# Expert turns of 128 rows, results scattered to node order, and a final sum on TensorE

### What is the reference?

```python
    xn = _layernorm(x, axis=-1)
    x = x + _L0_gnn_ref(xn, edge_attr_64, L0_gnn_W, L0_gnn_A, src, dst) + _L0_mix_ref(xn[None], L0_mix_kln_weight, L0_mix_kln_bias, L0_mix_vln_weight, L0_mix_vln_bias)[0]
    x = x + _L0_ffn_ref(_layernorm(x, axis=-1)[None], L0_ffn_gate_w, L0_ffn_gate_b, L0_ffn_w1, L0_ffn_b1, L0_ffn_w2, L0_ffn_b2, L0_ffn_gamma, L0_ffn_beta)[0]
    return x
...
    def _L0_ffn_ref(x, gate_w, gate_b, w1, b1, w2, b2, gamma, beta):
...
        gate_logits = x @ gate_w + gate_b
        topk_vals, topk_idx = jax.lax.top_k(gate_logits, K)
        topk_w = jax.nn.softmax(topk_vals, axis=-1)
        h = jax.nn.relu(jnp.einsum('bsh,ehf->bsef', x, w1) + b1)
        expert_out = jnp.einsum('bsef,efh->bseh', h, w2) + b2
        sel = jnp.take_along_axis(expert_out, topk_idx[:, :, :, None], axis=2)
        moe = jnp.sum(topk_w[..., None] * sel, axis=2)
        y = x + moe
        mu = jnp.mean(y, axis=-1, keepdims=True)
        var = jnp.var(y, axis=-1, keepdims=True)
        return (y - mu) / jnp.sqrt(var + EPS) * gamma + beta
```

### What does the change do?

The zero fill of `results` goes. In `node_update` the loops are unrolled, TensorE forms `x1` of turn i+1 ahead of the logits of turn i, `x1` stays in `agg` and `h` in `h_keep`, each row of which also carries its node number and first expert; GpSimd only scatters. Expert turns hold 128 rows in place of 256, with one buffer each for loaded rows and for results; rows load on SyncE's queue, four experts' weights are held and later ones load on ScalarE's queue, and GpSimd scatters each turn's results to node order (first choices in one half of `results`, second choices in the other). `final_norm` loads the two halves contiguously, two turns of buffers, and TensorE adds `h` and the two weighted rows in PSUM (the weights as scaled identities); VectorE normalises from PSUM.

```diff
...
-XB = 256
+XB = 128
+HW = D + 2
+WR = 4
 N_TURNS = (2 * N + NX * (XB - 1)) // XB + 1
-ZERO_DMAS = 13
...
-            for z in range(ZERO_DMAS):
-                sp.dma_start(to[z], zero[:, :]).then_inc(zero_out, 16)
-            sp.wait_ge(zero_out, 16 * ZERO_DMAS)
+            sp.wait_ge(mix_in, 16 * (2 * DC + 2))
...
+def load_expert(s, engine, e):
+
+    r = e % WR
+    engine.dma_start(s.w1_sb[:, r], s.w1[e].rearrange("(c p) f -> p c f", p=P)).then_inc(s.w_in[r], 16)
+    engine.dma_start(s.w2_sb[:, r], s.w2[e].rearrange("(c p) f -> p c f", p=P)).then_inc(s.w_in[r], 16)
...
-                pool.dma_start(turn_of(s.x1, i), x1b[:, :, :]).then_inc(x1b_out, 16)
+            for i in range(TURNS):
                 pool.wait_ge(slots_ready, i + 1)
-                pool.wait_ge(h_copied, i + 2)
-                pool.tensor_tensor(scatter_spare[:, 1:2], scatter_spare[:, 0:1], scatter_spare[:, 0:1], ALU.mult).then_inc(taken, 1)
...
+                for k in range(i * G, (i + 1) * G):
+                    for j in range(2):
+                        pool.indirect_dma_start(s.sorted, bass.IndirectOffsetOnAxis(ap=index[:, j, k:k + 1], axis=0), s.h_keep[:, k, :], None).then_inc(scattered, 16)
+            pool.wait_ge(scattered, 16 * 2 * NT)
...
+            sums(0)
+            norms(0)
+            for i in range(TURNS):
+                if i + 1 < TURNS:
+                    sums(i + 1)
+                slots(i)
+                if i + 1 < TURNS:
+                    norms(i + 1)
...
+            def to_x(i):
+                for k in range(i * G, (i + 1) * G):
+                    turn_xn(k)
+                    if k > i * G:
+                        sum_x(k - 1)
+                sum_x((i + 1) * G - 1)
+
+            to_x(0)
+            for i in range(TURNS):
+                if i + 1 < TURNS:
+                    to_x(i + 1)
+                for k in range(i * G, (i + 1) * G):
+                    turn_h(k)
+                    if k > i * G:
+                        logits(k - 1)
+                logits((i + 1) * G - 1)
                 places(i)
...
+            for e in range(NX):
+                count, start = turns(sp, e)
+                with sp.Fori(0, count) as b:
+                    n = turn_of(start, b)
+                    sp.wait_ge(rows_T, n + 1)
+                    sp.wait_ge(ids_taken, n + 1)
+                    sp.dma_start(rows[:, :], s.sorted[ds(b * XB + e * XL, XB), :]).then_inc(row_in, 16)
...
+                if 1 <= e <= NX - WR:
+                    act.wait_ge(w_used, e)
+                    load_expert(s, act, e + WR - 1)
...
+            prime(pool, s, res_out)
+            for e in range(NX):
+                count, start = turns(pool, e)
+                with pool.Fori(0, count) as b:
+                    n = turn_of(start, b)
+                    pool.wait_ge(res_ready, n + 2)
+                    pool.sem_inc(res_seen, 1)
+                    pool.indirect_dma_start(s.results, bass.IndirectOffsetOnAxis(ap=place[:, 0:1], axis=0), res[:, :], None).then_inc(res_out, 16)
...
+                    pe.wait_ge(xT_ready, n + 1)
                     for f in range(FC):
-                        if q == 0:
-                            pe.wait_ge(hid_ready, n * FC + f + 1)
...
+                    transpose(n + 1)
+                    pe.wait_ge(res_ready, n + 1)
+                    for f in range(FC):
+                        pe.wait_ge(hid_ready, n * FC + f + 1)
+                        last = pe.matmul(pY[:, :], hid[:, f, :], w2[:, r, f, :], start=(f == 0), stop=(f == FC - 1))
                     last.then_inc(y_done, 1)
...
+                    take_ids(n + 1)
+                    dve.wait_ge(ids_taken, n + 2)
+                    dve.wait_ge(res_ready, n + 1)
+                    dve.scalar_tensor_tensor(second[:, :], ids[:, ds(n, 1), 1:2].rearrange("p a k -> p (a k)"), float(e), second_rows[:, :], ALU.not_equal, ALU.mult).then_inc(place_link, 1)
+                    dve.wait_ge(place_link, n + 1)
+                    dve.wait_ge(res_out, 16 * n + 16)
+                    dve.tensor_tensor(place[:, :], second[:, :], ids[:, ds(n, 1), 0:1].rearrange("p a k -> p (a k)"), ALU.add)
+                    dve.wait_ge(y_done, n + 1)
+                    dve.tensor_tensor(res[:, :], pY[:, :], b2[:, e, :], ALU.add).then_inc(res_ready, 1)
+                for k in range(e * NT // NX, (e + 1) * NT // NX):
+                    dve.tensor_tensor(x1_of(s, k), x1_of(s, k), halves(s.beta_sb[:, :]), ALU.add).then_inc(x1b_ready, 1)
+                dve.wait_ge(res_ready, start + count + 1)
                 dve.memset(done[:, :], 0.0).then_inc(w_used, 1)
...
+        DB = 8
+        res = sb("f_res", [P, 2, 2, G, D], F32)
+        by = sb("f_by", [P, DB, 2, P], F32)
...
+        def fetch(engine, i, j):
+            engine.dma_start(res[:, i % 2, j, :, :], turn_of(s.results[j * NP:(j + 1) * NP, :], i)).then_inc(res_in[i % 2][j], 16)
...
+            fetch(sp, 0, 0)
+            fetch(sp, 1, 0)
+            fetch(sp, 1, 1)
+            for i in range(TURNS):
...
                 sp.wait_ge(o_ready, (i + 1) * G)
-                sp.dma_start(x1[:, :, :], turn_of(s.x1, i)).then_inc(x1_in, 16)
-                sp.wait_ge(o_ready, (i + 2) * G)
-                sp.dma_start(turn_of(s.out, i), o[:, :, :]).then_inc(out_out, 16)
-            sp.wait_ge(out_out, 16 * (TURNS + 1))
+                sp.dma_start(turn_of(s.out, i), s.h_keep[:, i * G:(i + 1) * G, 0:D]).then_inc(out_out, 16)
+                if i + 2 < TURNS:
+                    sp.wait_ge(y_done, (i + 1) * G)
+                    for j in range(2):
+                        fetch(sp, i + 2, j)
+            sp.wait_ge(out_out, 16 * TURNS)
...
-                    for q in tiles:
-                        for e in range(2):
-                            pool.indirect_dma_start(res[:, q, e, :], None, s.results, bass.IndirectOffsetOnAxis(ap=index[:, e, q:q + 1], axis=0)).then_inc(row_in[q][e], 16)
...
+        @block.tensor
+        def _(pe):
+            for k in range(NT):
+                i, q = k // G, k % G
+                if i >= 2:
+                    pe.wait_ge(scaled, (i - 2) * G + in_bank(q))
+                pe.matmul(y_of(k), s.ident[:, :], s.h_keep[:, k, 0:D], start=True, stop=False)
+                for j in range(2):
+                    pe.wait_ge(by_ready, 2 * k + j + 1)
+                    pe.wait_ge(res_in[i % 2][j], 16 * (i // 2) + 16)
+                    last = pe.matmul(y_of(k), by[:, k % DB, j, :], res[:, i % 2, j, q, :], start=False, stop=(j == 1))
+                last.then_inc(y_done, 1)
...
+            def statistics(i):
+                for q in range(G):
+                    dve.wait_ge(y_done, i * G + in_bank(q))
+                    last = dve.bn_stats(stats[:, q, :], y_of(i * G + q))
+                link(last)
+                dve.memset(spare[:, :], 0.0)
+                for q in range(G):
+                    last = dve.bn_aggr(mv[:, i % 2, q, :], stats[:, q, :])
+                last.then_inc(mv_ready, 1)
+                dve.wait_ge(mv_ready, i + 1)
...
+            for i in range(TURNS):
+                if i + 1 < TURNS:
+                    statistics(i + 1)
+                dve.wait_ge(std_ready, i + 1)
+                link(dve.reciprocal(rstd[:, :], std[:, i % 2, :]))
                 for q in range(G):
...
+                    dve.scalar_tensor_tensor(z[:, q, :], y_of(i * G + q), mv[:, i % 2, q, 0:1], scale[:, :], ALU.subtract, ALU.mult).then_inc(scaled, 1)
                 for q in range(G):
...
+                    k = i * G + q
+                    dve.wait_ge(scaled, k + 1)
+                    dve.scalar_tensor_tensor(halves(s.h_keep[:, k, 0:D]), halves(z[:, q, :]), rstd[:, q:q + 1], x1_of(s, k), ALU.mult, ALU.add).then_inc(o_ready, 1)
+                dve.wait_ge(o_ready, (i + 1) * G)
...
```

More of the change, by code:

```diff
@@ L170, in build @@
         s.total = sb("total", [1, 1], I32)
[L171 to L179, removed]
+        s.w1_sb = sb("w1_sb", [P, WR, DC, FF], F32)
+        s.w2_sb = sb("w2_sb", [P, WR, FC, D], F32)
+        s.b1_sb = sb("b1_sb", [P, NX, FC], F32)
+        s.b2_sb = sb("b2_sb", [P, NX, D], F32)
+        s.beta_sb = sb("beta_sb", [P, D], F32)
+        s.w_in = [nc.alloc_semaphore(f"w_in{r}") for r in range(WR)]
+        s.b_in = nc.alloc_semaphore("b_in")
+        s.semaphores.append(s.b_in)
         s.semaphores += s.w_in
@@ L1217, in node_update @@
         ends = sb("u_ends", [P, NX], F32)
[L1218 to L1223, removed]
+        tail = sb("u_tail", [P, HW], F32)
@@ L1230, in node_update @@
         x_t, xn_t = tiled(s.x), tiled(s.xn)
-        turn_of = lambda a, i: a.rearrange("(i q p) d -> i p q d", q=G, p=P)[ds(i, 1)].rearrange("a p q d -> p (a q) d")
         block = ctx.enter_context(nc.Block())
-        tile = lambda a, k: a[ds(k, 1), :, :].rearrange("a p d -> p (a d)")
         def tails(engine, half):
             engine.wait_ge(counts_set, 1)
```

(218 more changed lines are left out.)

369 lines of the change are left out of this document (110 added, 259 removed).

### What does the profiler show before the change?

The page is one execution under the profiler, slowest core; times in us unless marked ns, Lnnn a source line. Parts: engine busy times, 40 slices in busy tenths (PEclk is TensorE's granted clock), DMA queues, the critical chain, the costliest instruction groups (busy, mean ns, idle before and its releaser), DMA issues. The chain is left out here.

```text
span 2381.2 us, 41709 instructions
## 1 busy us (share of the span) xinstructions
PE 1684.3 (71%) x11741; PEld 1448.5 (61%) x11742; DVE 1099.2 (46%) x3052; ACT 649.2 (27%) x1065; POOL 1305.4 (55%) x1456
## 2 busy tenths in 40 slices
PE   6956665038788778778778777588659999999200
PEld 5956665036666666666656665577648888888200
DVE  7969999863333333333333333355511111111376
ACT  2319997001111111111111111133223333333110
POOL 2427777037777777777777777167721111111585
PEclk9999998556766766676676676677779999999655
DMA  7946664023333333333333336755552232353576
GB/s 264 325 152 236 225 230 152 1 59 112 110 112 111 111 112 110 111 112 110 111 112 110 111 112 222 262 179 201 191 185 70 72 109 90 108 164 110 159 213 192
DMA packets 206867, 347.46 MB, mean 146 GB/s; under 512 B 43489, under 2 KB 130481, under 8 KB 205142
## 3 DMA queue, kind: packets, MB, share of 16 engines
q1 hardware_dynamic: 131746, 174.60, 22.1%
q0 software_dynamic: 54672, 151.20, 21.2%
q10 hardware_dynamic: 20420, 21.37, 2.7%
HBM read 270.06 MB, written 77.80 MB: 146 GB/s over the span
## 5 line engine op out<-in xcount | busy, mean ns | idle before, releaser
L1031 POOL DMA_INDIRECT g_rows<-xn_rows,srcT x784 | 746.9, 953 | 327.9 <-issue 316.6
L1140 PE MATMUL g_pA<-g_place,g_rows 128*128 128x128 f32 x3136 | 745.0, 393 | 213.8 <-DMA g_rows<-xn_rows,srcT 130.4
L1140 PEld LDWEIGHTS g_pA<-g_place,g_rows 128*128 128x128 f32 x3136 | 595.0, 272 | 363.2 <-issue 252.5
L1093 DVE TENSOR_TENSOR agg<-agg,g_pA 128x256 f32 x196 | 82.7, 422 | 588.9 <-PE g_pA L1140 588.4
L1603 POOL DMA_DIRECT2D x_rows<-rows_by_expert x122 | 65.7, 538 | 393.4 <-PE x_pT L1625 375.3
L1673 DVE TENSOR_TENSOR x_res<-x_pY,b_sb 128x256 f32<-128x256 f32 x122 | 51.8, 425 | 413.7 <-PE x_pY L1641 413.7
L1633 PE MATMUL x_pH<-x_xT,w_sb 128*128 128x256 f32 x976 | 225.8, 385 | 12.7 <-issue 11.6
L1641 PE MATMUL x_pY<-w_sb,x_hid 128*128 128x256 f32 x976 | 220.8, 379 | 0.0
L1087 DVE TENSOR_SCALAR g_place<-g_ramp,relT,alphaT 128x128 f32<-128x128 f32 x784 | 207.0, 367 | 25.6 <-issue 24.7
L1633 PEld LDWEIGHTS x_pH<-x_xT,w_sb 128*128 128x128 f32 x976 | 188.1, 193 | 41.6 <-issue 14.2
L1019 ACT ACTIVATE g_sq<-g_dev 128x256 f32<-128x256 f32 x49 | 20.4, 416 | 699.6 <-DVE g_dev L1051 699.6
(11 more groups left out here) (298 smaller groups left out, 1938.5 us busy)
## 6 DMA issues: line engine op xcount, KB each, us to landing
t_low<-low_digits SPq DMA_DIRECT2D x98, 512.0 KB, 4.4
a_attr<-in_edge_attr SPq DMA_DIRECT2D x49, 512.0 KB, 5.2
results<-g_zero SPq DMA_DIRECT2D x13, 1280.0 KB, 24.3
w_sb<-in_w SPq DMA_DIRECT2D x32, 512.0 KB, 4.4
x_rows<-rows_by_expert POOLq DMA_DIRECT2D x124, 128.0 KB, 2.3
results<-x_res SPq DMA_DIRECT2D x122, 128.0 KB
g_rows<-xn_rows,srcT POOLq DMA_INDIRECT x784, 2.8
xt<-in_x SPq DMA_DIRECT2D x49, 128.0 KB, 3.5
```

Of the source, the lines that this page charges most:

```text
L1031: pool.indirect_dma_start(rows[:, t % GU, :], None, s.xn, bass.IndirectOffsetOnAxis(ap=s.srcT[:, t:t + 1], axis=0)).then_inc(row_in[t % GU ...
L1140: last = pe.matmul(pA[n][:, c, :], rows[:, q, c * P:(c + 1) * P], place[:, q, :], start=(m == 0 and c == 0), stop=(m == WT_TILES - 1 and c ...
```

### What were the times without the change?

| what | value |
|---|---|
| median of 3 runs | 2383.87 us (2378.54 to 2385.46) |
| the profiled execution | 2382.81 us, span 2381.2 us |
| busy: TensorE, VectorE, ScalarE, GpSimd | 71%, 46%, 27%, 55% |
| `node_update`, first to last GpSimd instruction | about 1518 to 1742 us |
| `experts`, first load to last bias sum | about 1747 to 2221 us |
| `final_norm` | about 2223 to 2381 us |

### What was predicted before the run?

It took expert turns to be bound by TensorE and last-stage turns to run in series; -20, +35 and +75 sum to +90 on 2384, rounded to 2470 us, between 2395 and 2545 8 times in 10.

### What happened to the run time?

Faster: a run takes 0.87% less time than it did.

The changed kernel takes 2362.11 us (2360.63 to 2364.82, 4 runs) against 2382.67 (2378.54 to 2385.46, 4 runs): a ratio of 0.9913, 95% interval 0.99 to 0.9925. It is 20.6 us faster. The profiled execution took 2362.9 us, its span 2361.1.

A forecast was written before the change was run, and what follows sets the result against it.

The forecast's parts named there:

- -20 up to and through the node turns: Node turns and the zero fill ahead of the next stage: 15 us and 5 us saved, -20 us together.
- +35 in the expert turns: Expert stage: about 108 turns of 4.5 us take 488 us against 450 busy, waits on the result buffer mostly hidden.
- +75 in the last stage: Final stage: gathers go, but five turns in series of some 36 us, 50 ahead and 10 behind, make 240 us.
- forecast -15: Node turns: GpSimd loses its sums and store, TensorE keeps its work, so only some 15 us are saved.
- TensorE keeps its work and now waits for VectorE's expert choice: Node turns: TensorE's work stays and it waits before placing rows, limiting the gain to some 15 us.
- forecast -5: Before the next stage: 5 us saved where the zero fill held that stage back.
- four of 128 columns take 0.60, 0.15 each, not half: Expert turns: price of a TensorE pass of 128 columns, against 0.226 us for 256, giving 4.5 us a turn.
- The estimate of 108 turns: Expert stage: about 108 turns of 128 rows, estimated from 12,500 rows and 61 turns before.
- The way named to the other side: Node and last stages: TensorE at full clock, node stage 50 us shorter, about 2350 us; faster by over 0.3%: chance 0.16.

### Why was the prediction wrong?

It forecast 2470 us from three terms: -20 up to and through the node turns, +35 in the expert turns, +75 in the last stage. The kernel takes 2362.11. All three were mis-sized in the same direction, by 18, 44 and 48 us, and the sign of the whole went with them.

**The main cause of the outcome** is the front half, and in it the order of the node turns. Forming the next turn's sums ahead of this turn's logits shortened the node stage: it is 24.4 us shorter than before, and with that order alone undone the kernel took 2394.85 us, 32.7 more. Leaving the zero fill out let the node stage start sooner; with the fill put back the kernel took 2377.27, 15.2 more. The last stage gives 27 us back.

**Node turns, forecast -15, measured -24.4.** The forecast relieved GpSimd and held TensorE's part fixed; the step that failed was "TensorE keeps its work and now waits for VectorE's expert choice". It does wait longer there, 26.4 us over seven turns against 15.1 before, but its wait for the norms falls from 20.1 us to 2.6, and the same 841 recorded instructions keep it busy for 131.7 us at a granted clock of 0.75, against 159.2 at 0.70. Its idle time in the stage hardly changed (70 us, 67 before): the gain lies in the busy time. With each turn finished before the next one's sums begin, the norms cost 21.6 us again, the clock is 0.70 and TensorE is busy for 150.7 us, in a stage of 233.5. TensorE's waits for the norms and for the choice (us in total, times, longest), before and then in the changed kernel:

```profile
PE u_pT L1462 <- DVE u_h L1330: 20.1, 7, 3.2
PE u_pP L1487 <- DVE u_both L1349: 15.1, 7, 5.4
```

```profile
PE u_pTh L1441 <- DVE h_keep L1313: 2.6, 1, 2.6
PE u_pP L1456 <- DVE u_both L1336: 26.4, 7, 3.8
```

**The zero fill, forecast -5, measured -13.7.** Only the wait at the barrier was counted. In the trace before, SyncE issues the fill from 1465.28 us, while gathers were issued until 1491, and 1460 to 1518 moves 357 GB/s at a DMA share of 0.91. From the issue of the last gather to the edge stage's last VectorE operation 22.8 us pass before, 15.0 in the changed kernel and 23.0 with the fill put back. The Trainium skill, "DMA: Bandwidth & Descriptors", section "Issuing engines are not separate DMA queues", says that transfers begun by different engines run on the same sixteen DMA engines and interleave. The trace agrees: the fill on SyncE's queue cost the gathers issued by GpSimd and the work behind them those 8 us. Another 3 us of the difference are not the fill's: the last gather was issued 3.0 us earlier than before, and only 0.6 later with the fill put back.

**Expert turns, forecast +35, measured -9.** Turns of 128 rows were priced from passes of 128 columns; the step that failed is the term "four of 128 columns take 0.60, 0.15 each, not half". 0.60 is the length of the group, whose modelled end overlaps the next; by starts the same timeline, which goes on with the two rows below, gives 1785.18 - 1784.74 = 0.44 us, 0.11 each, against 0.216 for 256 columns, so half. The changed kernel's passes take 0.111 and its turns 3.81 us, not 4.5. The estimate of 108 turns was exact. The Trainium skill, "Perfetto Trace Analysis", section "Summary: the profiler window per engine type", says that TensorE's reported end is an estimate; the trace agrees, with eight second-layer passes shown as 1.97 us long and followed after 1.81.

```profile
1785.18 3.62 PE L1641 MATMUL x_pY<-w_sb,x_hid 128*128 128x256 f32 x16
1788.64 0.59 PE L1633 MATMUL x_pH<-x_xT,w_sb 128*128 128x256 f32 x2
```

108 turns of 3.81 are 411 us, 39 less than the 450 busy before, but the stage gained only 9. Turns of 128 rows alone in the kernel before gained 2 us in the stage: experts with one turn leave no time to load the next weights and biases, and six waits of 4.9 to 6.2 us ate the gain, the passes behind them at the lower clock. With weights on ScalarE's queue and biases loaded ahead most of that is gone, and not for the depth of the weight store: with two experts held in place of four the kernel took 2365.78 us. In the changed kernel TensorE still waits 15.9 us for the single result buffer and 9 for rows. From the first pass to the last sum the turns take 452 us against 466, but from the last sum to the first instruction of the last stage 12.5 us pass against 3.0; behind the expert stage's last operation 7.7 of them hold no recorded work (0.3 before). The node stage ends alike: from its last scatter to the next recorded work 10.8 us pass, 4.4 before. No run took this apart, and its cause is open.

**Last stage, forecast +75, measured +27.** The mechanism was right: loads are issued behind the output of the turn two ahead of them, so turns run in series. With the loads issued ahead of that wait and nothing else changed, the kernel took 2290.81 us, 71.3 less, and the stage 117 us in place of 185. The sizes were off. Five turns take 27.7 us each, not 36, and 35.6 us pass ahead of the first output, not 50. Store and loads were priced at 14 us, by the old stage's average of 197 GB/s, which holds idle time; the loads land 9.6 us after their issue. The sums were priced at up to 17 us at the lower clock; only the first 3 us of a turn run at 0.50, then it is 1.00, and they take 10.1. Statistics and sweeps take 7, not 9. The term itself was added up loosely: the forecast length of 240 us is 82 more than the 158 named for the old stage, not 75.

The way named to the other side, about 2350 us, is near in its number only: it had TensorE at the full clock in the node turns and the last stage, a node stage 50 us shorter and a last stage no longer than before. The clock was 0.75 and 0.69, the node stage gained 24.4, the last stage lost 27, and the expert turns, which it did not name, gained 9.

### What carries over to other kernels?

Price a TensorE pass from start to start, never from the length of a group. A second buffer helps only if its load is issued when the buffer is free: look at the order of the queue's program, where a wait for an output ahead of the load can undo the buffer (71 us here). When turns are made smaller, look at what was hidden behind them: with the next expert's weights and biases loading behind turns of 7.35 us TensorE waited 11.6 us for them in all, and behind turns of 3.73 us 33.1.

### What did the runs show of the hardware?

A short wait was dear: behind one of 5.95 us, with expert turns of 128 rows in the kernel before, TensorE's granted clock was 0.50 (the lower level, 1.2 GHz), and sixteen first-layer passes took 3.78 us in place of 1.95. In the last stage of the changed kernel, after 17.8 us of which TensorE was busy for 1.9, the next 3.2 us of a turn's sums ran at 0.50 and the rest at 1.00.

A bulk store beside indirect gathers was not free: with the 13 stores of 1280 KB put back, at a DMA share of 0.90 over 58 us, the kernel took 15.2 us more.
